# Local attention in another order: probabilities divided by their sums on GpSimd ahead of turning, v as weights, output feature-major

## The edit

The exponentials of ScalarE now also give their sum along the row (`accum_out`). VectorE inverts the sums, and GpSimd multiplies the probabilities by them in place, for each half (`par`) of the heads by itself, before TensorE turns them. The product with v has v as the weights and the turned probabilities as the moving operand, so that the output comes out with features on the partitions and its turning falls away, as do the column of ones and the division of the output. The order of calls changes on all engines: ScalarE puts the square and the copy of the outputs between the two halves of the exponentials; VectorE does the rotation's sum and the normalising of keys one turn later (`unit_keys`) and the norms last, with the rotation waiting for the square; GpSimd does the two products first, then the copies, then the power.

```diff
--- before.py
+++ after.py
...
@@ -1996,12 +1995,12 @@
         rot_a, rot_b = s.sb("rot_a", [P, 2, 2, INNER]), s.sb("rot_b", [P, 2, 2, INNER])
         rot, kn = s.sb("rot", [P, 2, 2, INNER]), s.sb("kn", [P, 2, INNER])
         qt, kt = s.sb("qt", [P, 2, PAIRS, P]), s.sb("kt", [P, 2, PAIRS, 3 * WINDOW])
-        v, vmix = s.sb("v", [P, 3, WH, VW]), s.sb("vmix", [P, 2, WH, VW])
+        v, vmix = s.sb("v", [P, 3, WH, WD]), s.sb("vmix", [P, 2, WH, WD])
         ntop, shift = s.sb("ntop", [P, 2, 2, PAIRS]), s.sb("shift", [P, 2, 2, PAIRS])
         ex = s.sb("ex", [P, 2, 2, PAIRS, P])
         pt = s.sb("pt", [P, 2, 2, PAIRS, P])
-        inv = s.sb("inv", [P, 2, 2, PAIRS])
-        o, ot = s.sb("o", [P, 2, INNER]), s.sb("ot", [P, 2, PAIRS, P])
+        sums, inv = s.sb("sums", [P, 2, 2, PAIRS]), s.sb("inv", [P, 2, 2, PAIRS])
+        ot = s.sb("ot", [P, 2, PAIRS, P])
         qk_ps, t_ps = s.ps("qk_ps", [P, 2, CH]), s.ps("t_ps", [P, 2, CH])
         sv_ps = s.ps("sv_ps", [P, 2, 2, CH])
 
@@ -2015,15 +2014,13 @@
             s.sem("rotated"), s.sem("k_ready"), s.sem("t_full"), s.sem("qkt_copied"), s.sem("kprev_ready"))
         v_full, v_copied, vmix_ready = s.sem("v_full"), s.sem("v_copied"), s.sem("vmix_ready")
         s_full, topped, shift_ready, ex_ready = s.sem("s_full"), s.sem("topped"), s.sem("shift_ready"), s.sem("ex_ready")
-        pt_full, pt_copied, o_full, inverted, o_ready = (
-            s.sem("pt_full"), s.sem("pt_copied"), s.sem("o_full"), s.sem("inverted"), s.sem("o_ready"))
+        pt_full, pt_copied, inverted, weighted = (
+            s.sem("pt_full"), s.sem("pt_copied"), s.sem("inverted"), s.sem("weighted"))
         ot_full, ot_copied, out_full, added = s.sem("ot_full"), s.sem("ot_copied"), s.sem("out_full"), s.sem("added")
 
         with nc.Block() as block:
             @block.gpsimd
             def _(pool):
-                nc.gpsimd.memset(v[:], 1.0).then_inc(ready, 1)
-                nc.gpsimd.memset(vmix[:], 1.0).then_inc(ready, 1)
                 nc.gpsimd.memset(minus_half[:], -0.5).then_inc(ready, 1)
                 if blank is not None:
                     nc.gpsimd.memset(zeros[:], 0.0).then_inc(zeros_set, 1)
@@ -2103,7 +2100,7 @@
                     if i + 1 < NB:
                         pe.wait_ge(qkt_copied, 2 * i + 4)
                     for par in range(2):
-                        pe.wait_ge(ex_ready, 2 * i + par + 1)
+                        pe.wait_ge(weighted, 2 * i + par + 1)
                         for j in range(PAIRS):
                             mm = nc.tensor.transpose(t_ps[:, par, j * P:j * P + P], ex[:, sl, par, j], ident[:])
                         mm.then_inc(pt_full, 1)
@@ -2111,20 +2108,14 @@
                 def values(i):
                     sl = i % 2
                     pe.wait_ge(vmix_ready, 2 * i + 2)
-                    for par in range(2):
-                        pe.wait_ge(pt_copied, 2 * i + par + 1)
-                        for j in range(PAIRS):
-                            for win, of in ((0, vmix[:, sl]), (1, v[:, i % 3])):
-                                mm = nc.tensor.matmul(sv_ps[rows(win), sl, par, j * VW:j * VW + VW],
-                                                      pt[:, sl, par, j, rows(win)], of[:, 2 * j + par], start=True,
-                                                      stop=True, skip_group_check=True)
-                    mm.then_inc(o_full, 1)
-
-                def turn_o(i):
-                    sl = i % 2
-                    pe.wait_ge(o_ready, i + 1)
+                    pe.wait_ge(pt_copied, 2 * i + 2)
                     for j in range(PAIRS):
-                        mm = nc.tensor.transpose(sv_ps[:, sl, 0, j * P:j * P + P], o[:, sl, j * P:j * P + P], ident[:])
+                        for win, of in ((0, vmix[:, sl]), (1, v[:, i % 3])):
+                            for par in range(2):
+                                mm = nc.tensor.matmul(
+                                    sv_ps[WD * par:WD * par + WD, sl, 0, j * P + WINDOW * win:j * P + WINDOW * win + WINDOW],
+                                    of[:, 2 * j + par], pt[:, sl, par, j, rows(win)], start=True, stop=True,
+                                    skip_group_check=True)
                     mm.then_inc(ot_full, 1)
 
                 def output(i):
@@ -2142,8 +2133,6 @@
                         values(i)
                     if exists(i + 3):
                         project_qk(i + 3)
-                    if exists(i):
-                        turn_o(i)
                     if exists(i + 2):
                         turn_qk(i + 2)
                         project_v(i + 2)
@@ -2174,22 +2163,22 @@
                     nc.scalar.activation(squares[:, sl].rearrange("p h d -> p (h d)"),
                                          qk_ps[:].rearrange("p a n -> p (a n)"), ACT.Square).then_inc(squared, 1)
 
-                def exponentials(i):
+                def exponentials(i, par):
                     sl = i % 2
                     if i >= 2:
                         act.wait_ge(pt_full, 2 * i - 2)
-                    for par in range(2):
-                        act.wait_ge(shift_ready, 2 * i + par + 1)
-                        for j in range(PAIRS):
-                            h = 2 * j + par
-                            e = nc.scalar.activation(ex[:, sl, par, j], sv_ps[:, sl, par, j * P:j * P + P], ACT.Exp,
-                                                     scale=rnorm[:, sl, h:h + 1], bias=shift[:, sl, par, j:j + 1])
-                        e.then_inc(ex_ready, 1)
+                    act.wait_ge(shift_ready, 2 * i + par + 1)
+                    for j in range(PAIRS):
+                        h = 2 * j + par
+                        e = nc.scalar.activation(ex[:, sl, par, j], sv_ps[:, sl, par, j * P:j * P + P], ACT.Exp,
+                                                 scale=rnorm[:, sl, h:h + 1], bias=shift[:, sl, par, j:j + 1],
+                                                 accum_out=sums[:, sl, par, j:j + 1])
+                    e.then_inc(ex_ready, 1)
 
                 def copy_pt(i):
                     sl = i % 2
                     if i >= 2:
-                        act.wait_ge(o_full, i - 1)
+                        act.wait_ge(ot_full, i - 1)
                     for par in range(2):
                         act.wait_ge(pt_full, 2 * i + par + 1)
                         nc.scalar.activation(pt[:, sl, par].rearrange("p j n -> p (j n)"), t_ps[:, par],
@@ -2206,18 +2195,20 @@
                 def copy_v(i):
                     act.wait_ge(v_full, i + 1)
                     if i >= 3:
-                        act.wait_ge(o_full, i - 2)
+                        act.wait_ge(ot_full, i - 2)
                         act.wait_ge(vmix_ready, 2 * i - 2)
                     nc.scalar.activation(v[:, i % 3, :, 0:WD], sv_ps[:, i % 2, 0].rearrange("p (h d) -> p h d", h=WH),
                                          ACT.Copy).then_inc(v_copied, 1)
 
                 for i in range(-3, NB):
                     if exists(i + 1):
-                        exponentials(i + 1)
+                        exponentials(i + 1, 0)
                     if exists(i + 3):
                         square(i + 3)
                     if exists(i):
                         copy_ot(i)
+                    if exists(i + 1):
+                        exponentials(i + 1, 1)
                     if exists(i + 2):
                         copy_qkt(i + 2)
                         copy_v(i + 2)
@@ -2231,18 +2222,16 @@
                     pool.wait_ge(qkt_copied, 2 * max(i, 1))
                     if i >= 2:
                         pool.wait_ge(s_full, i - 1)
-                    if i >= 1:
-                        pool.wait_ge(vmix_ready, 2 * i)
                     j = max(i - 1, 0) % 2
                     nc.gpsimd.tensor_copy(kt[:, i % 2, :, WINDOW:2 * WINDOW],
                                           kt[:, j, :, 2 * WINDOW:3 * WINDOW]).then_inc(kprev_ready, 1)
 
                 def mix_values(i):
 
-                    pool.wait_ge(rnorm_ready, min(i + 2, NB))
+                    pool.wait_ge(kprev_ready, i + 1)
                     pool.wait_ge(v_copied, i + 1)
                     if i >= 2:
-                        pool.wait_ge(o_full, i - 1)
+                        pool.wait_ge(ot_full, i - 1)
                     nc.gpsimd.tensor_copy(vmix[0:WINDOW, i % 2, :, 0:WD], v[0:WINDOW, i % 3, :, 0:WD]
                                           ).then_inc(vmix_ready, 1)
                     pool.wait_ge(vmix_ready, 2 * i + 1)
@@ -2252,18 +2241,31 @@
                 def inverse_norm(i):
 
                     pool.wait_ge(norm_ready, i + 1)
+                    if i >= 1:
+                        pool.wait_ge(vmix_ready, 2 * i)
                     if i >= 2:
                         pool.wait_ge(ex_ready, 2 * i - 2)
                     nc.gpsimd.tensor_tensor(rnorm[:, i % 2], clipped[:, i % 2], minus_half[:],
```

(45 more changed lines are left out.)

## What the kernel has to compute

```python
def _layer(x, wqkv, qs, ksc, wo, lg, lb, w1, b1, w2, b2):      # twice; b=4, n=1024, 8 heads of 64
    h = shift_token(x)
    q, k, v = jnp.split(h @ wqkv, 3, axis=-1)                  # then to heads
    q, k = l2norm(q) * qs, l2norm(k) * ksc
    q, k = rotary_xpos(q, k)
    o = local_attention(q, k, v)
    x = x + o.transpose(0, 2, 1, 3).reshape(b, n, INNER) @ wo
...
def local_attention(q, k, v):                                  # WINDOW = 64, QK_SCALE = 8
    bq = q.reshape(b, h, w, WINDOW, d) * QK_SCALE
    bk, bv = look_around(bk), look_around(bv)                  # window before, and this one
    sim = jnp.einsum('bhwid,bhwjd->bhwij', bq, bk)
    sim = jnp.where((i < j) | (i > j + WINDOW) | (j == -1), -jnp.finfo(sim.dtype).max, sim)
    attn = jax.nn.softmax(sim, axis=-1)
    out = jnp.einsum('bhwij,bhwjd->bhwid', attn, bv)
```

## The kernel as it stood

| what | value |
| --- | --- |
| time, median of 3 runs (lowest to highest) | 3154.26 us (3149.56 to 3157.22) |
| profiled execution: its time, its span | 3143.76 us, 3142.0 us |
| busy share of the span: PE, DVE, ACT, POOL | 75%, 63%, 40%, 37% |
| one block of the first layer, 445.45 to 456.76 us: busy PE, DVE, ACT, POOL | 8.88, 8.80, 6.96, 5.56 us of 11.31 us |
| mean granted TensorE clock, first layer, 330 to 700 us | 0.98 |
| first and last exponential of the local attention start at | 332.2 us, 1186.7 us |

### Profiler output for the unedited kernel

The page is one execution under the profiler, slowest core; times in us unless marked ns, Lnnn a source line. Parts: engine busy times, 40 slices in busy tenths (PEclk is TensorE's granted clock), DMA queues, the critical chain, the costliest instruction groups (busy, mean ns, idle before and its releaser), DMA issues. The chain is left out here.

```text
span 3142.0 us, 49654 instructions
## 1 busy us (share of the span) xinstructions
PE 2364.8 (75%) x18408; PEld 1478.0 (47%) x18408; DVE 1985.7 (63%) x3133; ACT 1267.8 (40%) x2537; POOL 1156.8 (37%) x981
## 2 busy tenths in 40 slices
PE   5776777778677777856878888869588667767886
PEld 2665455543355553312222222458536467725764
DVE  4997777753577773347777677334347554538993
ACT  1001566653366663214655565446113436511111
POOL 2663444430244440013131311172522053429990
PEclk7998999998899997958896888779679869967996
DMA  1001200000000000020211110132300023110000
GB/s 37 1 1 36 67 2 1 1 8 0 31 2 1 1 1 8 6 70 12 62 43 46 50 37 12 48 111 83 101 2 2 8 109 106 58 29 1 1 1 28
DMA packets 92915, 96.19 MB, mean 31 GB/s; under 512 B 14178, under 2 KB 74498, under 8 KB 91658
## 3 DMA queue, kind: packets, MB, share of 16 engines
q1 hardware_dynamic: 62026, 65.15, 7.0%
q0 software_dynamic: 8192, 16.79, 1.6%
q10 hardware_dynamic: 22464, 11.14, 1.2%
HBM read 52.88 MB, written 39.78 MB: 29 GB/s over the span
## 5 line engine op out<-in xcount | busy, mean ns | idle before, releaser
L481 ACT ACTIVATE a_pr<-a_st 128x512 f32<-128x512 f32 (+1 forms) x512 | 266.9, 576 | 231.2 <-PE a_st L373 229.6
L604 DVE TENSOR_REDUCE a_tops<-a_ab 128x8 f32<-128x1024 f32 (+1 forms) x240 | 262.4, 1147 | 128.5 <-PE a_ab L280 125.1
L791 PE MATMUL a_ct_ps<-a_ident,a_pv 128*128 128x128 f32 x2048 | 281.2, 303 | 77.4 <-DVE a_pv L906 77.4
L791 PEld LDWEIGHTS a_ct_ps<-a_ident,a_pv 128*128 128x128 f32 x2048 | 269.4, 216 | 107.0 <-DVE a_pv L906 104.8
L2257 POOL TENSOR_TENSOR f0w_rnorm<-f0w_clipped,f0w_minus_half 128x16 f32<-128x16 f32 x64 | 185.5, 2899 | 333.8 <-DVE f0w_clipped L2281 333.7
L2185 ACT ACTIVATE f0w_ex<-f0w_sv_ps,f0w_shift,f0w_rnorm 128x128 f32<-128x128 f32 x512 | 185.4, 467 | 206.0 <-DVE f0w_shift L2317 206.0
L280 PE MATMUL a_ab<-a_kx,a_qx 48*128 48x128 bf16 (+3 forms) x1152 | 160.1, 313 | 110.6 <-DVE a_tops L604 46.0
L373 PE MATMUL a_st<-a_qx,a_kx 51*128 51x512 bf16 (+3 forms) x768 | 205.8, 372 | 3.1 <-ACT a_pr L481 1.8
L389 PE MATMUL a_ob<-a_pr,a_vq 128*32 128x512 f32 (+3 forms) x1536 | 197.9, 592 | 10.6 <-ACT a_osum L455 10.0
L1267 ACT ACTIVATE f_wc<-f_wall 128x772 f32 x170 | 143.6, 847 | 153.3 <-PE f_y_ps L1213 150.9
L1203 PE MATMUL f_h_ps<-f_xT,f_wc 128*128 128x128 f32 x1360 | 191.9, 288 | 6.3 <-DVE f_xT L1401 6.3
(11 more groups left out here) (321 smaller groups left out, 5330.5 us busy)
## 6 DMA issues: line engine op xcount, KB each, us to landing
a_stacked<-a_part SPq DMA_DIRECT2D x48, 256.0 KB, 3.7
f_xin<-slots_x SPq DMA_DIRECT2D x38, 256.0 KB, 3.2
slots_y<-f_y ACTq DMA_DIRECT2D x38, 256.0 KB, 2.3
f_wall<-in_f_wall SPq DMA_DIRECT2D x2, 3088.0 KB, 11.0
a_kx<-a_stacked SPq DMA_DIRECT2D x32, 192.0 KB, 3.6
a_qx<-a_stacked SPq DMA_DIRECT2D x32, 192.0 KB, 4.7
slots_x<-f0w_zeros SPq DMA_DIRECT2D x1, 3008.0 KB, 16.4
slots_x<-f0w_zeros SPq DMA_DIRECT2D x2, 1216.0 KB, 11.7
```

The costliest lines, as they stand in the source:

```text
L481: nc.scalar.activation(pr[:, i % PRS, e, at:CH], st[:, n % STB, 0:CH - at], ACT.Exp, scale=SCALE8).then_inc(exp_done, 1)
L604: nc.vector.tensor_reduce(out, ab[:, sl, :, 0:cols].rearrange("p j (a n) -> p j a n", n=P), AX.X, ALU.max).then_inc(ab_read["dve"], 1)
L791: mm = nc.tensor.matmul(ct_ps[:, 0:P], pv[:, i % 2, g].rearrange("p h d -> p (h d)"), ident[:], start=g == 0, stop=g == HEADS - 1)
```

## Measured

Change in run time: -2.4%.

| | before | changed |
| --- | --- | --- |
| time, median (lowest to highest) | 3153.93 us (3149.56 to 3157.22) | 3077.86 us (3065.91 to 3084.14) |
| ratio, 95% interval | | 0.9755 (0.9723 to 0.9787) |
| span of the profiled execution | 3142.0 us | 3064.2 us |
| first to last exponential of the local attention | 332.2 to 1186.7 us | 332.2 to 1107.9 us |
| one block, mean of 13 or 14 steady ones in the first layer | 11.23 us | 9.89 us |

The changed kernel is 76 us faster. Between the first and the last exponential 78.8 us are gone, and the span is shorter by 77.8 us: the gain lies within the two attention layers. There a steady block is 1.34 us shorter. 64 of these would be 86 us; the first and last blocks of a layer, in which not all stages run, gain less. The granted clock between 360 and 600 us is 1.00 in both kernels.

What follows compares the result with a forecast made beforehand. The prediction took a ring of waits between ScalarE and VectorE, with no engine full, to bound the kernel. Its new ring of 10.9 us against 11.3 us saved 0.4 us, times 64 blocks about 26 us: 3128 us, between 3086 and 3172.

Steps and rivals of the forecast that it cites:

- The old ring and its breaking: Local attention: ScalarE and VectorE take turns, exponentials standing between shift and square, VectorE waiting 2.29 us; the new order breaks this.
- The direction: Whole kernel: faster with chance 0.62, same 0.15, slower 0.23.
- The size: Whole kernel: 0.4 us saved a block, times 64 blocks about 26 us, giving 3128 us.
- the sum of the new ring: One local attention block, from its scores to the next block's: steps on several engines adding up to 10.9 us.
- four exponentials with reads, to the square: ScalarE: first half of a block's exponentials with accumulator reads, ahead of the square, 2.15 us.
- reciprocal, to the start of the second product: Between the second exponentials and GpSimd's second product: inverting the sums, 0.35 us.
- hand-overs besides: Delays between engines, added to the other steps of a block, about 0.4 us.
- The accumulator reads: ScalarE: eight added reads a block, one per exponential, 0.19 us each.
- The second product: GpSimd: the second of two added 128x512 products, priced at 1.2 us in a block, from a like one of about 1.16 us.
- The way to a slower kernel: ScalarE: reads not overlapping the next exponential add 1.0 us, 11.9 us a block, about 3190 us; slower had chance 0.23.
- The products lie on the ring and may collide with VectorE: GpSimd: two products, about 1.16 us each, help set the block's time and may be slowed, as value copies seemed (1.30, 0.96).
- Output division and output turning as removed work: Each block: the change removes the 0.69 us division of the outputs and their 0.66 us turning on TensorE.

## Looking back

### Why the prediction was wrong

The main cause of the measured time is the order on ScalarE: the square of the next projection no longer waits behind all eight exponentials. With the square and the copy of the outputs moved between the halves of the exponentials, and nothing else changed in the kernel before, it took 3057.12 us, a ratio of 0.9725 (0.9690 to 0.9759); the whole change gives 0.9755 (0.9723 to 0.9787). The square is the part of this move that the trace shows at work: VectorE's only wait in a block, for the square, fell from 2.29 to 0.90 us. The new data flow adds nothing to the gain: put in alone, with the old order, it made the kernel slower, 3238.95 us (1.0291, 1.0249 to 1.0333). There a block took 11.79 us at full clock instead of 11.23 us, and 12.64 to 13.03 us where the granted clock fell.

**The old ring and its breaking: right.** The prediction said that ScalarE and VectorE took turns in one ring (a chain of waits that closes from block to block), exponentials, square, norms, rotation, keys, maxima, shift, and that the new order breaks it. Taking four exponentials out of that ring shortened a block from 11.23 to 9.71 us.

**The direction: right. The size: wrong.** It forecast 26 us (0.4 us a block) and at best 68 us; 76 us were measured, 1.34 us a block. The step that failed is the sum of the new ring, 10.9 us where 9.89 us were measured. It added up ten terms for a block, from its scores to the next block's. The same steps start to start in the changed kernel's trace, from the end of one block's scores to the end of the next:

| step | in the sum | in the trace |
| --- | --- | --- |
| maxima and first shift | 1.1 | 1.06 |
| four exponentials with reads, to the square | 2.15 | 1.98 |
| square | 0.9 | 0.92 |
| copy of the outputs | 0.5 | 0.48 |
| four exponentials with reads | 2.15 | 1.74 |
| reciprocal, to the start of the second product | 0.35 | 0.50 |
| second product | 1.2 | 1.04 |
| rest of turning | 0.55 | 0.55 |
| mask and scores | 1.6 | 1.63 |
| hand-overs besides | 0.4 | 0 |
| sum | 10.9 | 9.90 |

1. *The accumulator reads were priced at their whole duration.* The sum took a start-to-start distance of 0.345 us for an exponential and added 0.19 us for its read. In the trace exponentials with reads start 0.43 to 0.45 us apart, so a read costs 0.09 us. The two groups together measure 3.72 us and not 4.3 us, and about 0.24 us of that is the square's wait for TensorE's projection, as the group without this wait takes 1.74 us. A duration was added to a distance. The Trainium skill, page Perfetto Trace Analysis, section Optimizing Scalar/DVE Operations, says of the fixed data-access overhead of an instruction on these engines that its profiled latency is about twice the time for which the engine is busy, since the write-acknowledgement half overlaps with the next instruction. By it a read, which gives one column, costs about 0.1 us (an estimate from this page and the row's 0.19 us). The trace agrees, with 0.09 us.
2. *Hand-overs, the delays from one engine to the next, were counted twice.* Distances between starts already hold them, and 0.4 us came on top. Only the way over the reciprocal took clearly more than its term, by 0.15 us.
3. *The second product was priced at 1.2 us*, from a like one of 1.16 us, and took 1.04 us.

**The way to a slower kernel did not come about.** The prediction named one: reads that don't overlap with the next exponential, so that exponentials start 0.66 us apart. They start 0.44 us apart.

**The products lie on the ring and may collide with VectorE: half right, and no collision.** The steps that end last in the changed kernel's trace close a ring that is in part another than the prediction's. TensorE works without a break from 447.07 us to the end of the projection of q and k at 452.62 us: turning, mask, scores, values, projection. ScalarE follows with the square (452.66 us), the copy of the outputs, the second exponentials and the copies of q and k, which end at 456.91 us, and the next turning starts at 456.96 us, 9.89 us after the last. Maxima and first exponentials lie beside this ring, about 0.2 us shorter than TensorE's way to the square. Rotation, second reciprocal and second product lie beside ScalarE's part, about 0.1 us shorter: the product ends at 457.34 us, and the first half of turning at about 457.43 us (an estimate, half of the 0.93 us from turning to mask). So the sum of the prediction's steps comes to the measured block only because the branches are of nearly the same length.

Without the products the block stayed at 9.89 us (3073.74 us), without the reads too (3073.98 us), as the product then ended last, and without both it was 9.53 us (3053.59 us). The 0.36 us are what the four reads of the second exponentials come to, at 0.09 us each. So reads and products together cost 0.36 us a block, and either alone seems free. In both runs without reads the square waited 0.47 or 0.48 us for the projection, so the reads of the first exponentials cost nothing. No collision shows: the products took 1.04 us each, and VectorE's operations beside them kept their durations.

**Output division and output turning as removed work: no gain.** With both kept and the new order made, a block took the same 9.53 us (3051.93 us, 0.9699, 0.9671 to 0.9728) as with both gone and the reads and products left out. VectorE divided while ScalarE ran the first exponentials, and TensorE turned the outputs behind the projection while ScalarE computed the square.

### What to carry to other kernels

In a software pipeline find the ring that spans two engines and ask which instruction in it waits only for program order on its engine; moving it ahead of a long group that nobody in the ring needs can be worth more than taking work away. Price a step by the distance between starts, never by a distance plus a duration, and add no hand-over to distances. Where taking one suspected cost away changes nothing, take two away together before calling them free: branches of equal length hide each other.

### What the runs showed that was not expected

The normalising of keys took 0.98 us before and 0.69 us after, and the copies of v on GpSimd went from 1.30 and 0.96 us to 0.64 and 0.61 us, with the same shapes. Timelines of GpSimd, of before and then of the changed kernel:

```profile
463.47 1.30 POOL L2246 COPY f0w_vmix<-f0w_v 64x512 f32<-64x512 f32 x1
464.83 0.96 POOL L2249 COPY f0w_vmix<-f0w_v 64x512 f32<-64x512 f32 x1
```

```profile
447.84 0.64 POOL L2235 COPY f0w_vmix<-f0w_v 64x512 f32<-64x512 f32 x1
448.54 0.61 POOL L2238 COPY f0w_vmix<-f0w_v 64x512 f32<-64x512 f32 x1
```

Before, the first copy overlaps with the rotation's sum (463.07 to 464.29 us) and the second with the normalising of keys (464.33 to 465.31 us), both VectorE operations with two inputs in SBUF; after, no operation of that kind runs beside the copies. The Trainium skill, page SBUF — State Buffer, section Who interferes with whom, says that a VectorE instruction with two SBUF inputs contends with a GpSimd instruction that reads SBUF. The traces agree with it, also within one kernel: with the old order and the new data flow, a block in which they overlap has copies of 1.30 and 0.96 us and a normalising of 0.98 us, and the next, in which the copies run beside other work, 0.60, 0.61 and 0.69 us, while the rotation's sum, which starts during the second copy, takes 1.50 us instead of 1.23 us:

```profile
404.24 0.96 POOL L2239 COPY f0w_vmix<-f0w_v 64x512 f32<-64x512 f32 x1
...
415.33 0.61 POOL L2239 COPY f0w_vmix<-f0w_v 64x512 f32<-64x512 f32 x1
```

```profile
403.75 0.98 DVE L2308 TENSOR_TENSOR f0w_kn<-f0w_rot,f0w_rnorm 128x512 f32<-128x512 f32 x1
...
415.52 1.50 DVE L2305 TENSOR_TENSOR f0w_rot<-f0w_rot_a,f0w_rot_b 128x1024 f32<-128x1024 f32 x1
417.06 0.69 DVE L2308 TENSOR_TENSOR f0w_kn<-f0w_rot,f0w_rnorm 128x512 f32<-128x512 f32 x1
```

No run tried it by itself. With the split alone the normalising of keys still took 0.98 us and the gain was there, so it is a small part at most.

The other is the clock in the run with the old order and the new data flow. In one block TensorE stood idle for 3.57 us, and behind that its granted clock was 0.50, the level of 1.2 GHz, from 412.05 to 413.75 us and 1.00, the level of 2.4 GHz, from 415.10 us on; the block took 13.03 us. In the block ahead of it TensorE stood idle for 2.77 us, the clock stayed at 1.00, and the block took 11.79 us. Leaving out TensorE's turning of the outputs had joined two waits of 1.21 us into one long one, so that with the old order less work on TensorE went with a slower TensorE.
